# A transformer layer on eight cores: Q and half of K by Strassen's seven products ahead of attention

**Trace summary.** One profiled execution on the slowest core, in us unless ns is written; L12 is line 12 of the kernel. 1 busy time (PEld: TensorE's weight loads), 2 busy tenths in 40 slices (PEclk: granted clock), 3 DMA queues, 4 the chain that ended last, 5 costly groups with the idle time before them and its releaser, 6 DMA issues.

```text
span 1737.1 us, 26859 instructions; the slowest of 8 cores (1734.4 to 1737.1 us)
## 1 busy us (share of the span) xinstructions
PE 1698.2 (98%) x9557; PEld 917.9 (53%) x9690; DVE 1101.7 (63%) x1315; ACT 681.6 (39%) x767; POOL 171.2 (10%) x216
## 2 busy tenths in 40 slices
PE   6999999999999999998999999999999999999997
PEld 2444444444444444443444485766758485766743
DVE  4525566666555565568876785756657575756757
ACT  0035556555555545567234322223131322223124
POOL 3001000000001001101141200000000000000000
PEclk9999999999999999999999999999999999999999
DMA  9954423233336224429554746465564646455564
GB/s 134 168 101 68 97 67 74 67 74 73 80 73 99 61 58 73 70 45 151 141 211 105 169 74 97 76 95 83 89 95 77 98 74 98 76 95 82 90 98 194
DMA packets 46176, 167.04 MB, mean 96 GB/s; under 512 B 4908, under 2 KB 4960, under 8 KB 42336
## 3 DMA queue, kind: packets, MB, share of 16 engines
q0 software_dynamic: 31504, 115.97, 41.8%
q1 hardware_dynamic: 14544, 49.36, 8.6%
HBM read 251.27 MB, written 23.12 MB: 158 GB/s over the span
## 4 chain that ended last, share of the span: by engine, by line
PE 94%; DMA 2%; issue 1%; DVEq 1%; ACT 1%; DVE 1%; POOL 0%; ACTq 0%; POOLq 0%
PE ps L941 21%; PE ps L947 20%; PE ps L631 12%; PE ps L640 11%; PE ps L635 6%; PE ps L782 6%; PE ps L842 6%; PE ps L920 5%; PE ps L1036 3%; PE ps L811 2%; DMA W<-wvc 1%; DMA H<-wvc 1%; PE ps L908 0%; ACT X L1134 0%; DVEq L1327 0%
## 5 line engine op out<-in xcount | busy, mean ns | idle before, releaser
L1397 DVE TENSOR_TENSOR X<-X 128x1024 f32<-128x1024 f32 x224 | 274.5, 1225 | 243.3 <-ACT X L1134 235.9
L1134 ACT ACTIVATE X<-ps,neg_b 128x1024 bf16<-128x1024 f32 x256 | 284.3, 1112 | 246.6 <-PE ps L842 226.8
L640 PE MATMUL ps<-W,H 128*128 128x512 bf16 x747 | 186.8, 382 | 3.8 <-DMA W<-wvc 2.5
L1199 ACT ACTIVATE ps<-ps 128x512 f32<-128x512 f32 x88 | 51.2, 582 | 300.2 <-PE ps L947 186.4
L782 PE MATMUL ps<-X,H 128*128 128x512 bf16 x506 | 151.0, 379 | 3.5 <-ACT X L1134 2.1
L842 PE MATMUL ps<-X 128*128 128x512 bf16 x470 | 140.6, 379 | 0.7
L635 PE MATMUL ps<-H,W 128*128 128x512 bf16 x502 | 129.2, 379 | 0.4
L631 PE MATMUL ps<-H 128*128 128x512 bf16 x501 | 128.6, 379 | 0.7 <-issue 0.2
L631 PE MATMUL ps<-H,W 128*128 128x512 bf16 x500 | 126.1, 379 | 0.9 <-issue 0.5
L640 PEld LDWEIGHTS ps<-W,H 128*128 128x128 bf16 x768 | 74.5, 99 | 94.3 <-issue 10.4
L1488 DVE TENSOR_TENSOR ps<-ps,H 128x512 f32<-128x512 f32 x88 | 61.5, 699 | 83.0 <-PE ps L941 67.3
(11 more groups left out here) (211 smaller groups left out, 2762.4 us busy)
## 6 DMA issues: line engine op xcount, KB each, us to landing
H<-wu POOLq DMA_DIRECT2D x22, 1024.0 KB, 10.4
W<-wu POOLq DMA_DIRECT2D x20, 1024.0 KB, 10.1
b_bc<-wu POOLq DMA_DIRECT2D x20, 1024.0 KB, 10.6
H<-xtc POOLq DMA_DIRECT2D x16, 512.0 KB, 38.1
W<-wqt POOLq DMA_DIRECT2D x16, 512.0 KB, 7.6
xpieces<-xn SPq DMA_DIRECT2D x32, 256.0 KB, 3.1
xbo_scr<-xpieces SPq DMA_DIRECT2D x32, 256.0 KB, 3.6
H<-xbo_scr SPq DMA_DIRECT2D x8, 1024.0 KB, 6.0
```

What stands on the lines that cost most here:

```text
L640: return t.matmul(bank[b], x_t(blk // 4, i)[:, half(blk % 4, 128)], w[:, half(i % 4, 512)], start=(i == i0), stop=(i == i1 - 1))
L1134: a.activation(out=pbuf[n % 3], in_=pair[turn(h, tc) % 2], func=AF.Exp, bias=neg_b[:, h:h + 1]).then_inc(a_exp, 1)
L1397: v.tensor_add(acc, acc, pbuf[n % 3]).then_inc(d_acc, 1)
```

**Starting point.**

| | before |
|---|---|
| time, median of 3 runs (lowest to highest) | 1783.16 us (1739.55 to 2081.51) |
| profiled execution, time | 1738.81 us |
| profiled execution, span of the slowest core | 1737.1 us |
| TensorE (PE) busy | 1698.2 us, 98% of the span |
| VectorE (DVE) busy | 1101.7 us, 63% |
| ScalarE (ACT) busy | 681.6 us, 39% |
| GpSimd (POOL) busy | 171.2 us, 10% |
| PE in the chain that ended last | 94% of the span |
| data moved by this core's DMA queues | 167.04 MB, mean 96 GB/s |
| granted clock of TensorE, mean | 0.998 to 0.999 on every core |

**Computes.**

```python
q = (x @ Wq.T + bq).reshape(b, s, h, dh) * jnp.cos(rot)
k = (x @ Wk.T + bk).reshape(b, s, h, dh) * jnp.sin(rot)
v = (x @ Wv.T + bv).reshape(b, s, h, dh)
scores = jnp.einsum('bshd,bthd->bhst', q, k) / sqrt(dh) * spiral_weight[None, :, None, None]
out = jnp.einsum('bhst,bthd->bshd', softmax(scores), v).reshape(b, s, d) @ Wo.T + bo
x = _layernorm(x + out)
x = _layernorm(x + gelu(x @ proj1.T + proj1_bias) @ proj2.T + proj2_bias)
```

**Patch.** Q and K of the core's own 1,024 tokens are made for all 16 heads between the V stage and attention. There are 16 units, alternately Q and K of a pair of heads. In a unit the weights are a 2x2 of blocks (two heads by two halves of the input width), and so are the tokens (two halves of the width by two halves of the tokens). Seven products of 8 matmuls each replace the eight direct ones of 8; VectorE and GpSimd make the sums of weights and tokens, and ScalarE and VectorE combine the products. Results go in bf16 to a DRAM scratch of 16 slices and are loaded back one head at a time. Only K of the other half of the sequence (two jobs a head) and V remain as filler within attention, so a head now has 2 + V_JOBS[h] jobs, and heads 13 and 14 have two. `wqt` is replaced by `wqk`, both matrices laid out by pairs on the host; half of Wk is thus loaded twice in different layouts. The tokens of the other half (`xtc` 8 to 15) are loaded during the units, one for each of eight.

```diff
 def jobs(h):
-    return 6 + V_JOBS[h] if h < 13 else 7 if h == 13 else 5 if h == 14 else 0
-
+    return 2 + V_JOBS[h] if h < 13 else 2 if h < 15 else 0
 
 
 def job(h, j):
-    if h == 13 and j == 6:
-        return "k", 15, 0
-    if h == 14:
-        return ("k", 15, j + 1) if j < 3 else ("q", 15, j - 3)
-    if j < 4:
-        return "k", h + 1, j
-    if j < 6:
-        return "q", h + 1, j - 4
-    return ("v",) + V_SEQ[20 + sum(V_JOBS[:h]) + j - 6]
-
+    if j < 2:
+        return "k", h + 1, 2 + j
+    return ("v",) + V_SEQ[20 + sum(V_JOBS[:h]) + j - 2]
+
+
+def rate(h):
+    return jobs(h) if h < 13 else 3 if h == 13 else 4
 
 
 def job_ends(h, j):
-    if h < 13:
-        return (16 * j + 15) // jobs(h)
-    return (16 * j + 15) // 8 if j < 6 else 15
+    return (16 * j + 15) // rate(h)
...
+PAIRS = [("q", 2 * (u // 2)) if u % 2 == 0 else ("k", 2 * (u // 2)) for u in range(16)]
+NU = len(PAIRS)
...
+        own_side = {1: X[:, 8192:12288], 3: H[:, 49152:53248], 4: X[:, 0:4096],
+                    6: X[:, 4096:8192], 7: X[:, 12288:16384],
+                    2: H[:, 8192:12288], 5: H[:, 4096:8192]}
+        own11, own21 = H[:, 8192:12288], H[:, 12288:16384]
+        own12, own22 = H[:, 0:4096], H[:, 4096:8192]
+        own_raw = [H[:, 45056:49152], H[:, 36864:40960], bo_bc[:].bitcast(BF16)]
+        own_pair = [xpieces[:].bitcast(BF16), b2_bc[:, 0:1024].bitcast(BF16)]
+        own_one = [H[:, 53248:54272], H[:, 54272:55296]]
+        own_out = [wslab[1], H[:, 63488:65536]]
+
+        def own_blocks(u):
+            return own_raw[u % 3].rearrange("p (b c) -> p b c", b=4)
+
+        def own_pairs(u):
+            return own_pair[u % 2].rearrange("p (b c) -> p b c", b=2)
+
+        def own_weights(u, m):
+            return {1: own_pairs(u)[:, 1], 2: own_pairs(u)[:, 0], 3: own_blocks(u)[:, 3],
+                    4: own_blocks(u)[:, 1], 5: own_one[u % 2], 6: own_blocks(u)[:, 2],
+                    7: own_blocks(u)[:, 0]}[m]
...
+            for u in range(NU):
+                e.wait_ge(a_own, 2 * u + 2)
+                e.dma_start(out=qk_scr[u], in_=own_out[u % 2]).then_inc(s_qk[u % 2], 16)
...
+            for u in range(3):
+                load(own_raw[u], wqk[u], s_own[u])
             load(wk[0], wkt[0], s_wk[0])
-            load(wslab[1], wqt[0], s_wq)
-            for i in range(8, 16):
-                load(H[:, half(i, 2048)], xtc[i], s_x[i])
+            load(ident_sb[:], ident, s_id)
+            for i in range(4):
+                e.wait_ge(s_x[i], 16)
+            e.tensor_tensor(own_side[3], own12, own22, ALU.subtract).then_inc(g_ox, 1)
+            for i in range(4, 8):
+                e.wait_ge(s_x[i], 16)
+            e.wait_ge(d_v, 4)
+            e.tensor_tensor(own_side[4], own21, own11, ALU.subtract).then_inc(g_ox, 1)
+            for u in range(3, NU):
+                e.wait_ge(pe_o7, u - 2)
+                load(own_raw[u % 3], wqk[u], s_own[u % 3])
+                if u < 11:
+                    load(H[:, half(u + 5, 2048)], xtc[u + 5], s_xo)
...
+            def load_heads(h):
+
+                if h == 15:
+                    e.wait_ge(s_xbo[0], 256)
+                    e.wait_ge(s_xbo[1], 256)
+                e.dma_start(out=kbuf[h][:, 0:1024],
+                            in_=qk_scr[h // 2 * 2 + 1, :, half(1 - h % 2)],
+                            ).then_inc(s_kl[h % 2], 16)
+                e.dma_start(out=qbuf[h % 2], in_=qk_scr[h // 2 * 2, :, half(1 - h % 2)],
+                            ).then_inc(s_ql[h % 2], 16)
+
+            e.wait_ge(pe_o7, NU)
+            e.wait_ge(s_qk[0], 112)
+            e.wait_ge(s_qk[1], 112)
+            load_heads(0)
...
+                if h < 15:
+                    if h > 0:
+                        e.wait_ge(pe_sc, 16 * h)
+                    load_heads(h + 1)
...
+            def own_product(u, m):
+                w = own_weights(u, m)
+                for i in range(8):
+                    ins = t.matmul(fbank(u, BANK_OF[m]), w[:, half(i, 128)],
+                                   own_side[m][:, half(i, 512)],
+                                   start=m in (3, 4) and i == 0, stop=True,
+                                   skip_group_check=True)
+                return ins
+
+            def own4(u):
+                if u < 2:
+                    t.wait_ge(g_ox, 2)
+                    t.wait_ge(d_v, 10 + 4 * u)
+                else:
+                    t.wait_ge(a_own, 2 * u - 3)
+                t.wait_ge(s_own[u % 3], 16 * (u // 3 + 1))
+                own_product(u, 4).then_inc(pe_o4, 1)
+
+            def own3(u):
+                if u < 2:
+                    t.wait_ge(d_v, 11 + 4 * u)
+                else:
+                    t.wait_ge(a_own, 2 * u - 2)
+                own_product(u, 3).then_inc(pe_o3, 1)
+
+            def own2(u):
+                t.wait_ge(d_ow, u + 1)
+                t.wait_ge(a_o4, u + 1)
+                own_product(u, 2).then_inc(pe_o2, 1)
+
+            def own1(u):
+                if u == 0:
+                    t.wait_ge(d_ox, 1)
+                t.wait_ge(d_ot, u + 1)
+                own_product(u, 1).then_inc(pe_o1, 1)
+
+            def own5(u):
+                own_product(u, 5).then_inc(pe_o5, 1)
+
+            def own67(u):
+                t.wait_ge(a_o0, u + 1)
+                if u == 0:
+                    t.wait_ge(d_ox, 2)
+                own_product(u, 6)
+                if u == 0:
+                    t.wait_ge(d_ox, 3)
+                own_product(u, 7).then_inc(pe_o7, 1)
+
+            own4(0)
+            own4(1)
+            own3(0)
+            own3(1)
+            own2(0)
+            own2(1)
+            own1(0)
+            own5(0)
+            own67(0)
+            own1(1)
+            own5(1)
+            for u in range(2, NU):
+                own67(u - 1)
+                own4(u)
+                own3(u)
+                own2(u)
+                own1(u)
+                own5(u)
+            own67(NU - 1)
+
+            t.wait_ge(s_xo, 128)
+            t.wait_ge(a_own, 2 * NU - 2)
+            v_job(8, 0)
+            v_job(9, 1)
+            t.wait_ge(a_own, 2 * NU)
             t.wait_ge(s_wk[0], 16)
-            t.wait_ge(d_v, 9)
-            k_job(0, 0)
-            t.wait_ge(d_v, 10)
-            k_job(1, 1)
-            t.wait_ge(s_wq, 16)
-            t.wait_ge(d_v, 11)
-            q_job(0, 2)
-            t.wait_ge(d_v, 12)
-            q_job(1, 3)
-            t.wait_ge(d_v, 15)
             k_job(2, 6)
-            t.wait_ge(d_v, 13)
-            v_job(8, 4)
-            t.wait_ge(d_v, 14)
-            v_job(9, 5)
+            k_job(3, 7)
             t.wait_ge(d_v, 17)
             v_job(10, 4)
-            t.wait_ge(d_v, 16)
-            k_job(3, 7)
             t.wait_ge(d_v, 18)
             v_job(11, 5, 0, 11)
...
+            def own4_copy(u):
+                a.wait_ge(pe_o4, u + 1)
+                if u >= 2:
+                    a.wait_ge(d_ot, u - 1)
+                a.activation(out=s4_buf[u % 2], in_=fbank(u, 1), func=AF.Copy).then_inc(a_o4, 1)
+
+            def own0_copy(u):
+                a.wait_ge(pe_o1, u + 1)
+                a.activation(out=fbank(u, 3), in_=fbank(u, 0), func=AF.Copy).then_inc(a_o0, 1)
+
+            def own_inner(u):
+                a.wait_ge(pe_o5, u + 1)
+                if u >= 2:
+                    a.wait_ge(d_of, u - 1)
+                a.activation(out=sc_buf[u % 2], in_=fbank(u, 1, 2), func=AF.Copy).then_inc(a_oc, 1)
+
+            def own_pair_out(u, k):
+
+                kind, h = PAIRS[u]
+                h += 1 - k
+                a.wait_ge(d_of, u + 1)
+                if k == 0 and u >= 2:
+                    a.wait_ge(s_qk[u % 2], 16 * (u // 2))
+                sc, b = (qsc, bqs) if kind == "q" else (sinv, bks)
+                a.activation(out=own_out[u % 2][:, half(k)], in_=fbank(u, 2 * k, 2),
+                             func=AF.Identity, scale=sc[:, h:h + 1],
+                             bias=b[:, h:h + 1]).then_inc(a_own, 1)
...
+            for u in range(2, NU):
+                own_pair_out(u - 1, 0)
+                own4_copy(u)
+                own_pair_out(u - 1, 1)
+                own0_copy(u)
+                own_inner(u)
+            own_pair_out(NU - 1, 0)
+            own_pair_out(NU - 1, 1)
...
+            def own_sums(u):
+                b = own_blocks(u)
+                v.wait_ge(s_own[u % 3], 16 * (u // 3 + 1))
+                if u >= 2:
+                    v.wait_ge(pe_o5, u - 1)
+                v.tensor_add(own_pairs(u), b[:, 2:4], b[:, 1:2].to_broadcast([128, 2, 1024]))
+                v.tensor_add(own_one[u % 2], b[:, 3], b[:, 0])
+                v.drain()
+                b = own_raw[u % 3].rearrange("p (a b c) -> p a b c", a=2, b=2)
+                v.tensor_sub(b[:, :, 0], b[:, :, 0], b[:, :, 1]).then_inc(d_ow, 1)
+
+            def own_short(u):
+                v.wait_ge(pe_o3, u + 1)
+                v.wait_ge(a_o4, u + 1)
+                if u >= 2:
```

(161 more changed lines are left out.)

7 lines of the change are left out of this document (3 added, 4 removed).

**After the run.** Slower: a run takes 1.3% more time than it did.

The changed kernel is slower: 1.0128 times the kernel before (95% interval 1.0077 to 1.0179), with runs of 1759.65 and 1763.77 us against 1739.50 and 1739.55 us. Timed once more on another chip it took 1.0134 times as long (1.0119 to 1.0149), 1762.0 us against 1738.87 us.

A forecast was written before the change was run, and what follows sets the result against it. TensorE was taken to bound the kernel where the change acts. The terms -27.6 + 12 + 4 + 3 gave -8.6 us from 1738.8 us; the forecast was 1731 us, range 1718 to 1755 us.

The forecast's parts named there:

- The gross gain of 128 matmuls, 27.6 us: Q and own-half K: 1024 direct matmuls removed, 896 added ahead of attention; 128 fewer at 0.216 us save 27.6 us.
- Loads and stores hidden beneath the units: In the units: loads of weights and tokens take 10 us at 158 GB/s, and should just hide under 12.1 us of matmuls.
- About 3 us lost at the start: Before attention: the first two units wait for VectorE's weight and token sums, about 3 us.
- 12 us lost in heads 13 and 14, as VectorE sets their pace: Heads 13 and 14: VectorE's row sums and reciprocals hold them at 28 and 33 us, so 12 us of gain are lost.
- 4 us lost in the heads with two or three V jobs, nothing in the others: Attention heads with two or three V jobs: 4 us more of the gain from removed filler is lost.
- The way to the other side, 1760 us: If Q/K stores and loads share 158 GB/s, units take 13.3 us or more, short heads wait too: 1760 us.

**Why the prediction was wrong.**

It forecast 1731 us, 7.8 us less than before (8.6 us by its own sum); the kernel takes 1762 us, 1.3% more.

Main cause: the 960 matmuls taken out of attention had covered the time in which TensorE waits for VectorE's results and for two transfers, and TensorE now stands still there in every head. With only these matmuls removed and nothing put ahead, heads 1 to 15 took 518.0 us on core 0, as in the changed kernel (518.3 us), 42 us over their pure length (the length before, less 0.216 us for each matmul taken out); that exceeds the 27.6 us that Strassen's products save.

- **The gross gain of 128 matmuls, 27.6 us: right.** The units ran at 196.7 us for 896 matmuls, 3.2 us over pure pace.
- **Loads and stores hidden beneath the units: right.** One wait of 0.58 us for weights at the start, none later.
- **About 3 us lost at the start: near in size, not in kind.** 4.4 us were lost up to the end of head 0, but only 0.7 us of the units' 3.2 us was a wait for VectorE's sums; 0.6 us was the wait for weights and the rest small gaps.
- **12 us lost in heads 13 and 14, as VectorE sets their pace: near in size, in kind about half.** The lengths that it estimated, 28 and 33 us, give 10 us and not 12. The heads took 30.7 and 34.5 us, a loss of 14.5 us, and with the row sums cut to 64 columns 8.0 us of loss were left, with waits for exp above all.
- **4 us lost in the heads with two or three V jobs, nothing in the others: the step that failed.** Heads 1 to 7 lost 19.6 us and heads 8 to 12, with four V jobs, 9.0 us. The prediction gives no working for the 4 us; it speaks of VectorE's row sums as a pace, and no term of it is the moment at which TensorE asks a result back. There is one in each head: the maxima of the norms of the next head's Q and K, which VectorE makes behind a row sum and a multiply. In the typical head they come 3.4 us after TensorE issues the sums of squares, and they came after 3.3 us before; but TensorE's own work up to there fell from 3.3 to 2.4 us, as nine matmuls of filler became five. The waits for the maxima rose from 2.2 to 20.0 us. With the row sums cut to 64 columns the maxima came after 2.4 us, and the changed kernel fell by about 24 us, the kernel before by 4 us.
- **Not in the sum at all: transfers that do not get shorter with the head.** The reciprocals' round trip through DRAM stood behind 2 MB of weights; the old head 1 of 46 us covered that, the new one of 34 us did not. Head 1 lost 7.4 us on core 0, and as much with the small row sums. With the round trip issued first the kernel was 3.3 us faster. Head 9 lost 4.4 us, 2.6 us of it waits for the next chunk of Wv. These two heads differ from core to core (36.4 to 41.1 us and 37.5 to 42.4 us), which makes 3.2 us of the 6 us by which the slowest core is now beyond core 0.
- **The way to the other side, 1760 us: the time came, its condition did not.** It rested on units of 13.3 us; they took 12.3 us. That the short heads would wait as well was its second half, and this made nearly the whole loss (42.5 of 46.9 us on core 0). That its time was met is luck.

The Trainium skill (Perfetto Trace Analysis, Identifying Performance Opportunities) says that the same gap repeated through a stretch can mean too little SBUF or PSUM for the next tile. Here the repeated gap of 1.0 us had another cause: it vanished with shorter row sums and the same buffers. The same page (Optimizing DMA Performance, Optimization Strategies) says to optimize the engines that TensorE waits for; the run with small sums agrees, with 24 us.

What stays open: how the remaining loss of heads 13 to 15 (about 8 us with small sums) divides between exp, the chain of maxima and the lower clock was not taken apart. Nor was it tested what the one row sum in front of the maxima costs apart from VectorE's total, for instance by putting the maxima ahead of it.

**What to carry to other kernels.**

Work of TensorE that stands between its own dependent steps is not worth its duration alone: it pays for the waits that it covers. Before moving such filler away, go through each result that TensorE asks back from another engine and compare the time from request to delivery, with the queue in front of it, to the filler that stays. Then do the same for each transfer that must land within a head. A total that fits does not show this: VectorE had 28.4 us of work in heads of 34.1 us here, and TensorE waited for it in each of them. The delivery can be read in the trace of the kernel before: 3.3 us, just covered by 3.3 us of work. A saving of one eighth of the moved matmuls did not pay for what their removal uncovered.

**What the runs showed of the hardware.**

A single wait of 3.6 us cost TensorE more than itself. It came in head 1 of the changed kernel, on core 0, from 355.9 to 359.5 us. The granted clock fell to 0.5 of full, the 1.2 GHz level, at 358.1 us, while TensorE stood still, and stayed there until 364.9 us, 6.8 us in all. The matmuls issued in that stretch start 0.43 us apart (0.85 us for two) where it is 0.216 us otherwise. The 13 matmuls issued from 359.94 us up to 365.19 us took 5.25 us and not 2.8 us. The Trainium skill (TensorE: Matmul & The Clock Gate, "Wait — 56ns, not 53.3ns?") states 426.7 ns and 215.7 ns from start to start for 512 columns at the two levels; the trace agrees with both.

The heads that lack filler most show the same without one wait as long: from 780 to 820 us, in heads 13 and 14 of the changed kernel, TensorE is busy for 74% of the time, in many waits of 0.2 to 2.9 us, and its mean granted clock is 0.86. In heads 2 to 12, with one wait of 0.6 to 2.0 us for the maxima in each, it was 1.00. In the kernel before its mean over the whole span was 0.998 or more on every core.
